# Second attention of a hybrid block: preparation from PSUM, 1 KB part stores without repeats, first stacks loaded between the chunks

## The chip, the core and the metric

The kernel runs on one core of one Trainium2 chip. A core has TensorE (PE; its weight loads are listed apart as PEld), VectorE (DVE), ScalarE (ACT), GpSimd (POOL) and SyncE (SP), which here only issues transfers; 16 DMA engines move the data between device memory and SBUF. The metric is the device time of one execution in microseconds (us), lower is better.

## What is computed

Eight sequences of 256 tokens and width 128 pass four layers, each added to its input after a layer norm: a gated linear attention, a mixture of eight experts with a shared expert, a second attention, and the same mixture again. The change is in the second attention, cut here to its core (16 heads of 8 dims):

```python
Q = (x @ Wq).reshape(B, S, H, dk).transpose(0, 2, 1, 3)
K = (x @ Wk).reshape(B, S, H, dk).transpose(0, 2, 1, 3)
V = (x @ Wv).reshape(B, S, H, dv).transpose(0, 2, 1, 3)
r = _sinusoid_rel_pos(S, dk)
term1 = jnp.einsum('bhqd,bhkd->bhqk', Q, K)
term2 = jnp.einsum('bhqd,kd->bhqk', Q, r)
term3 = jnp.einsum('hd,bhkd->bhk', u, K)[:, :, None, :]
term4 = jnp.einsum('hd,kd->hk', v, r)[None, :, None, :]
scores = (term1 + term3 + _rel_shift(term2 + term4)) / sqrt(dk)
attn = softmax(scores)
out = einsum('bhqk,bhkd->bqhd', attn, V).reshape(B, S, H * dv) @ Wo + bo
```

Since r is made of sines and cosines, the shifted second term is a product of the query, turned by its own position, with fixed position rows. The relative shift gives two forms, one for keys up to the query (lower) and one for keys past it (upper, with the query of the next token).

## The kernel before

The program is written by hand, engine by engine; each engine runs its instructions in order and waits on semaphores. 2048 tokens are worked as 16 tiles of 128, and in the preparation as four **chunks** of 512 tokens (two sequences each).

A score is one matmul in bfloat16 over 96 rows: six products of 8 dims for content and six for position. To keep float32 accuracy each number is cut into three bfloat16 parts (high, middle, low); the products pair parts of query and key (the **stacks**: `qlo`, `qup` of 96 rows, `kst` with 48 rows of keys and 48 of positions, each row 16 heads x 256 tokens). There are two sets of stacks, `par` 0 and 1, for even and odd sequences.

Preparation, for each chunk: PE projects the transposed activations `xT` to query, swapped query and key (line 672); ACT copies each out of PSUM into SBUF (lines 1386 to 1393, `raw`), POOL and DVE turn the query by cosine and sine (lines 1518 to 1523, 1152 to 1158, `rot`), ACT casts the high part (1375), DVE or POOL subtract it (1141, 1533), ACT casts the middle part (1402), DVE or POOL subtract again for the low part (1166, 1528). PE also computes query, next key and two values per token (line 682), from which DVE makes `nsd`, the score of a token with the next one (1127 to 1134), and ACT copies the values (1412).

The parts lie in SBUF with head and dim on partitions (`pb`), and the stacks want product and dim on partitions. The turn goes through device memory: `store_parts(c)` stores a chunk's parts with 6 transfers (query parts in 1 KB runs; key parts three, two and one times over), and `load_stacks(b, par)` loads a sequence's stacks with 13 transfers in 512-byte runs. All of them are issued by SP, in program order, through one helper (line 292). Chunks 0 and 1 are stored, waited for, and stack 0 is loaded with sequence 0; then chunks 2 and 3 are stored, waited for, and stack 1 is loaded with sequence 1. Then a loop loads sequence b + 2 as soon as the scores of sequence b are done.

Each sequence has 8 units of scores (two query tiles, four groups of four heads). A unit is: scores on PE (lines 710 to 734), a masked pick and a maximum on DVE (1193, 1196), exponentials on ACT (1422), transposes on PE (753), copies on ACT (1429), the weighting by values on PE (770). PE waits for a sequence's stack ahead of its first unit (line 698), and ahead of the first of all for the values, line 688.

Of the kernel before, what the change touches and what calls it, by code (L numbers as in the profile page):

```python
# [38 lines left out]
RUNS = [3, 2, 1]  # L39
NPROD = sum(RUNS)  # L40
# [16 lines left out]
C_COS1 = C_LAST + NT  # L57
# [5 lines left out]
W_ALL = W_COL + 5  # L63

# [21 lines left out]
def build_program(nc, x_in, weights, spread_w, consts, rows, positions, row96,  # L86
                  token_ids, clear_row, w1, w2, w3, w1s, w2s, w3s, out, last_phase=4):
    with ExitStack() as ctx:
# [38 lines left out]
        rowb = sb("rowb", [P, 2, D])  # L127
        rpos = sb("rpos", [DH, 2, SEQ])
        rpb = sb("rpb", [DH, 3, SEQ], BF16)
        arena = sb("arena", [P, 24700])  # L130
        used = [0]

        def cut(*shape, dt=F32):
# [4 lines left out]
            assert used[0] <= 24700  # L138
# [23 lines left out]
        slotf, ecmp, eidf = cut(NT), cut(SLOT_TILES, NE), cut(2, SLOT_TILES)  # L162

        used[0] = 0
        vnext = cut(NT, D)
        after_shared = used[0]
        raw = cut(2, 4, CH)
        rot = cut(2, 4, CH)
        after_raw = used[0]
        pb = cut(NC, 12, CH, dt=BF16)  # L170

        used[0] = after_shared
        prT = cut(2, HG, QT * P)
        vring = cut(2, QT, H * VW)
        pr = cut(2, HG, SEQ)
        osb, otok, t4 = cut(2 * HG, P), cut(2, H, 9), cut(2, D)
        assert used[0] <= after_raw
        used[0] = after_raw
        stacks = cut(2, 3, H, SEQ, dt=BF16)
        kst, qlo, qup = stacks[:, :, 0], stacks[:, :, 1], stacks[:, :, 2]  # L180
        vals = cut(NT, D)
# [10 lines left out]
        query_parts = dram("query_parts", [3, 3, P, TOK + P], BF16)  # L192
        key_parts = dram("key_parts", [NPROD, P, TOK], BF16)
# [6 lines left out]
        a_here, ffn_here, b_here, clear_here = [signal(n) for n in ("a_here", "ffn_here", "b_here", "clear_here")]  # L200
        consts_cast, ids_set = signal("consts_cast"), signal("ids_set")
# [51 lines left out]
        b_proj, b_raw = signal("b_proj"), signal("b_raw")  # L253
        b_rot, b_rotp = signal("b_rot"), signal("b_rotp")
        b_hi, b_mid = signal("b_hi"), signal("b_mid")
        b_rest, b_restp = signal("b_rest"), signal("b_restp")
        b_low, b_lowp = signal("b_low"), signal("b_lowp")
        b_parts = [signal(f"b_parts{c}") for c in range(NC)]
        b_pos, b_pos_out = signal("b_pos"), signal("b_pos_out")
        b_tok, b_tokv, b_tokd = signal("b_tok"), signal("b_tokv"), signal("b_tokd")  # L260
        b_tsum, b_nsd = signal("b_tsum"), signal("b_nsd")
# [14 lines left out]

        N_STORE = 3 + len(RUNS)
        N_CONST = 3
        N_BATCH = 4 * len(RUNS) + 1

        def rests(c):

# [554 lines left out]
        def _(dve):  # L837
# [101 lines left out]
            def ffn(f, l, before):  # L939
# [105 lines left out]
                for k in range(KI):  # L1045
                    hidden_step(2, k)
# [639 lines left out]
```

## Time and profile before

| what | us |
|---|---|
| median of 3 runs (650.88 to 651.58) | 651.05 |
| the profiled execution: its own time | 651.45 |
| its span, first to last instruction | 649.6 |
| preparation of the second attention, last columns of `xT` to first scores | 248.1 to 307.7 |
| scores of sequence 0, then the wait for stack 1 | 307.7 to 338.4 |
| scores of sequences 1 to 7 and their outputs | 338.4 to 498 |
| second mixture of experts | 498 to 649.6 |

The busy shares of the page (PE 84%, DVE 63%, ACT 52%, POOL 28%) are averages over stages that wait for different things, so the stages are read one by one. Times below are us from the start of the span. The profiled execution is 0.4 us above the median.

### The profile page before, as it was taken

How to read it: one execution, taken by the hardware profiler on the slowest of the kernel's cores; microseconds unless marked ns; L12 is line 12 of the kernel's file. 1: busy time of each engine (PE TensorE's matmuls, PEld its weight loads, DVE VectorE, ACT ScalarE, POOL GpSimd, SP SyncE). 2: the span in 40 equal slices, each digit the busy share in tenths (PEclk: the TensorE clock that was granted, in tenths of full speed). 3: DMA queues.
4: the chain of work that ended last, by engine and by line, in shares of the span. 5: the costliest groups of instructions: out<-in, count | busy, mean ns of one | idle time of the engine just before them, and what ended most of it. 6: DMA issues, size and time to landing. Idle time of an engine off the chain costs nothing.

```text
span 649.6 us, 13502 instructions
## 1 busy us (share of the span) xinstructions
PE 548.9 (84%) x4042; PEld 363.6 (56%) x4043; DVE 407.6 (63%) x1022; ACT 341.0 (52%) x734; POOL 180.7 (28%) x232
## 2 busy tenths in 40 slices
PE   2988568979999968364859999999997797999997
PEld 2322163545666545254748878778875354566654
DVE  4799774623333274995749999999995472333323
ACT  6311076223333355753648999999996622233331
POOL 0377600451222303763002121211111035133220
PEclk9999877999999996786789999999999799899999
DMA  8950000022111080249893754685200001211104
GB/s 296 343 99 0 1 1 1 26 57 35 35 36 30 10 159 9 105 154 209 232 137 68 116 81 79 90 120 82 41 3 1 1 21 60 36 34 32 35 10 131
DMA packets 79846, 48.95 MB, mean 75 GB/s; under 512 B 10980, under 2 KB 76066, under 8 KB 79804
## 3 DMA queue, kind: packets, MB, share of 16 engines
q1 hardware_dynamic: 77312, 44.26, 32.4%
q0 software_dynamic: 2496, 4.22, 1.9%
q8 instruction: 19, 0.31, 0.2%
q14 instruction: 19, 0.16, 0.1%
HBM read 32.17 MB, written 17.20 MB: 76 GB/s over the span
## 4 chain that ended last, share of the span: by engine, by line
PE 55%; DVE 17%; issue 8%; ACT 8%; SPq 6%; DMA 4%; POOL 1%; DVEq 0%; ACTq 0%; POOLq 0%
PE PS L610 8%; PE PS L753 7%; PE PS L590 6%; PE PS L595 6%; SPq L292 6%; PE PS L770 4%; PE PS L518 4%; PE PS L602 3%; ACT xn L1296 3%; PE PS L525 3%; DVE PS L899 3%; DVE arena L908 2%; PE PS L710 2%; PE PS L530 2%; DVE stats L853 1%
## 5 line engine op out<-in xcount | busy, mean ns | idle before, releaser
L1422 ACT ACTIVATE arena<-PS,nmax 128x256 f32<-128x256 f32 x256 | 101.3, 488 | 17.1 <-DVE nmax L1200 15.7
L1497 POOL DMA_INDIRECT token_out<-arena,slot_ids x46 | 45.2, 983 | 129.4 <-DVE arena L1055 129.4
L1196 DVE TENSOR_REDUCE mxs<-PS 128x4 f32<-128x1024 f32 x64 | 78.4, 1224 | 2.2
L1429 ACT COPY arena<-PS 128x512 f32<-128x512 f32 x128 | 70.8, 625 | 9.1 <-PE PS L753 9.1
L753 PE MATMUL PS<-C,arena 128*128 128x128 f32 x512 | 70.3, 281 | 1.1 <-ACT arena L1429 0.9
L1356 ACT COPY arena<-PS 128x512 f32<-128x512 f32 x46 | 27.0, 586 | 79.4 <-PE PS L602 79.4
L610 PEld LDWEIGHTS PS<-w3t,arena 128*128 128x128 f32 x368 | 44.5, 191 | 34.4 <-issue 34.4
L1055 DVE COPY arena<-PS 128x128 f32 (+1 forms) x46 | 13.4, 292 | 79.8 <-PE PS L610 79.8
L753 PEld LDWEIGHTS PS<-C,arena 128*128 128x128 f32 x512 | 56.5, 143 | 5.8 <-ACT arena L1422 1.0
L1193 DVE COPY_PREDICATED PS<-msk,PS 128x512 f32<-128x512 uint8 x64 | 44.1, 690 | 19.5 <-PE PS L729 8.9
L610 PE MATMUL PS<-w3t,arena 128*128 x368 | 52.6, 286 | 3.2 <-ACT arena L1356 3.2
L1491 POOL DMA_INDIRECT slot_rows<-xn,slotu x32 | 30.9, 966 | 82.7 <-DVE slotu L1019 73.6
L1482 POOL TENSOR_TENSOR arena<-arena 128x512 f32<-128x512 f32 x32 | 40.4, 1266 | 37.8 <-DVE arena L908 34.1
L590 PE MATMUL PS<-w,arena 128*128 x92 | 49.3, 618 | 0.0
L595 PE MATMUL PS<-w,arena 128*128 x92 | 48.0, 604 | 0.0
L1062 DVE TENSOR_TENSOR arena<-arena,PS 128x512 f32<-128x512 f32 x46 | 31.6, 688 | 25.0 <-PE PS L595 18.8
L1351 ACT ACTIVATE arena<-PS 128x512 f32<-128x512 f32 x46 | 27.5, 597 | 36.8 <-PE PS L590 36.8
L518 PEld LDWEIGHTS PS<-w3t,arena 128*128 128x128 f32 x256 | 33.7, 200 | 21.5 <-DVE arena L948 15.4
L431 PE MATMUL PS<-C,xn 128*128 128x128 f32 x80 | 19.6, 392 | 30.9 <-ACT xn L1296 30.9
L770 PE MATMUL PS<-arena 128*32 128x128 f32 x1024 | 41.4, 279 | 0.5 <-DVE arena L1241 0.5
L1343 ACT ACTIVATE arena<-PS 128x512 f32<-128x512 f32 x32 | 18.6, 597 | 44.2 <-PE PS L525 43.0
L518 PE MATMUL PS<-w3t,arena 128*128 128x128 f32 x256 | 37.1, 291 | 4.9 <-DVE arena L948 4.5
(155 smaller groups left out, 1057.8 us busy)
## 6 DMA issues: line engine op xcount, KB each, us to landing
arena<-query_parts SPq DMA_DIRECT2D x32, 192.0 KB
query_parts<-arena SPq DMA_DIRECT2D x12, 384.0 KB, 3.9
w<-w_dram SPq DMA_DIRECT2D x2, 2048.0 KB, 14.3
arena<-query_parts SPq DMA_DIRECT2D x32, 128.0 KB
arena<-key_parts SPq DMA_DIRECT2D x8, 384.0 KB
slot_rows<-crow SPq DMA_DIRECT2D x2, 1483.5 KB, 12.1
arena<-slot_rows SPq DMA_DIRECT2D x46, 64.5 KB, 1.9
w3t<-w_dram SPq DMA_DIRECT2D x8, 256.0 KB, 6.4
```

The costliest lines, as they stand in the source:

```text
L518: ins = nc.tensor.matmul(PS[:, 4, t * P:(t + 1) * P], hT[:, k, t * P:(t + 1) * P], w3t[:, NE, k], start=(k == 0 and t == 0), stop=(k == KI ...
L590: nc.tensor.matmul(PS[:, k % 2], xrT[:, k], w12[:, e, 0:INTER], start=True, stop=True).then_inc(e_gate[f].sem, 1)
L595: nc.tensor.matmul(PS[:, 2 + k % 2], xrT[:, k], w12[:, e, INTER:2 * INTER], start=True, stop=True).then_inc(e_up[f].sem, 1)
L610: ins = nc.tensor.matmul(PS[:, 7, 0:P], ehT[:, k % 2, j * P:(j + 1) * P], w3t[:, e, j], start=(j == 0), stop=(j == KI - 1))
L753: ins = nc.tensor.transpose(PS[:, 5 + a // 2, ((a % 2) * QT + j) * P:((a % 2) * QT + j + 1) * P], pr[:, k % 2, a, j * P:(j + 1) * P], ident)
L770: ins = nc.tensor.matmul(PS[VW * a:VW * (a + 1), 7, 0:P], vring[:, par, j, h * VW:(h + 1) * VW], prT[:, k % 2, a, j * P:(j + 1) * P], star ...
L1193: nc.vector.copy_predicated(main[:, :, qt * P:(qt + 1) * P], msk[:, qt], PS[:, 4].rearrange("p (a j) -> p a j", a=HG)).then_inc(s_pick.sem, 1)
L1196: nc.vector.tensor_reduce(mxs[:, k % 2], main, AX_X, ALU.max).then_inc(s_max.sem, 1)
L1422: nc.scalar.activation(pr[:, k % 2, a], main[:, a], ACT.Exp, scale=SCALE, bias=nmax[:, (k // HG) % 2, h:h + 1]).then_inc(s_exp.sem, 1)
L1429: nc.scalar.copy(prT[:, k % 2, 2 * a:2 * a + 2].rearrange("p a t -> p (a t)"), PS[:, 5 + a])\
L1482: nc.gpsimd.tensor_tensor(zb[:, e], qT[:, bass.ts(c, CH)], hb[:, e % 4], ALU.mult)\
L1497: pool.indirect_dma_start(token_out[:, :], bass.IndirectOffsetOnAxis(ap=slot_ids[:, s:s + 1], axis=0), er[:, s], None, bounds_check=TOK - ...
```

## The change

- Queries, swapped queries and keys stay in PSUM: two sets of four banks, one for even and one for odd chunks. DVE adds the bias and turns them with one instruction that reads PSUM, and subtracts the high part from PSUM. ACT casts the high parts from PSUM. POOL makes every low part and has no other share in it.
- The products for `nsd` are made from the transposed query and key (`prods`), and PE sums them with a matmul against a selector (`dots`).
- Parts are stored once each, four transfers for a chunk, each issued as soon as its low part is there. The upper query is shifted by one token in SBUF, so that its load starts at a whole sequence.
- `load_stacks` takes 22 transfers: 8 of 16 rows, 14 of 8 rows (key parts one product at a time).
- SP stores chunk 0, waits for it, loads stack 0 with sequence 0; then stores chunk 1, waits, loads stack 1 with sequence 1; then stores chunks 2 and 3. Stack 1 lies over the parts of chunks 0 and 1.
- PE projects chunk 0 ahead of the last two transposes of the layer norm. The position parts are made during the first mixture of experts.

```diff
-RUNS = [3, 2, 1]
-NPROD = sum(RUNS)
+QUERY_PART = [0, 1, 0, 1, 0, 2]
+KEY_PART = [0, 0, 1, 1, 2, 0]
+NPROD = len(KEY_PART)
+CONTENT, KEY, LOW, UP = range(4)
...
+        stack_0 = cut(3, H, SEQ, dt=BF16)
+        before_parts = used[0]
+        pb = cut(NC, 12, CH, dt=BF16)
+        used[0] = before_parts
+        stack_1 = cut(3, H, SEQ, dt=BF16)
+        assert used[0] <= before_parts + 2 * 12 * CH // 2
+        stacks = (stack_0, stack_1)
+        kst, qlo, qup = [[stack[:, j] for stack in stacks] for j in range(3)]
...
+        parts = dram("parts", [NC, 4, 3, P, CH], BF16)
...
-                load(query_parts[2].rearrange("c p t -> p c t")[:, :, TOK:TOK + P],
-                     repeated(xT[:, TOK:TOK + P].bitcast(BF16)[:, 0:P], 3), b_pos_out)
+                for r, j in enumerate(KEY_PART):
+                    load(pos_parts[r], rpb[:, j], b_pos_out)
...
+                    for t in range(4):
+                        sp.wait_ge(b_low.sem, b_low.item(4 * c + t))
+                        load(parts[c, t].rearrange("c p t -> p c t"), pb[:, c, 3 * t:3 * t + 3], b_parts[c])
+
+                def stack_constants(par):
+                    load(qup[par][STK:STK + 1], row96[0:1].rearrange("a (h t) -> a h t", h=H), b_stack[par])
+                    load(kst[par][STK:STK + 1], row96[1:2].rearrange("a (h t) -> a h t", h=H), b_stack[par])
+                    load(kst[par][HALF:STK], pos_parts.rearrange("c d (a t) -> (c d) a t", a=1)
                          .to_broadcast([HALF, H, SEQ]), b_stack[par])
-                    load_stacks(par, par)
+
+                def load_stacks(c, par):
+
+                    def part(t, first, count):
+                        return parts[bass.ds(c, 1), t, first:first + count, :, par * SEQ:(par + 1) * SEQ].rearrange(
+                            "a c (d h) t -> (a c d) h t", d=DH)
+
+                    def rows(r0, count):
+                        return slice(r0 * DH, (r0 + count) * DH)
+
+                    turned = ((qlo[par], LOW), (qup[par], UP))
+                    for r0, first, count in ((0, 0, 2), (2, 0, 2), (4, 0, 1), (5, 2, 1)):
+                        src = part(CONTENT, first, count)
+                        for dst in (qlo[par], qup[par]):
+                            load(dst[rows(r0, count)], src, b_stack[par])
+                        for dst, t in turned:
+                            load(dst[rows(NPROD + r0, count)], part(t, first, count), b_stack[par])
+                    for r, j in enumerate(KEY_PART):
+                        load(kst[par][rows(r, 1)], part(KEY, j, 1), b_stack[par])
+
+                sp.wait_ge(ln_var[2].sem, ln_var[2].item(NC - 1))
+                sp.wait_ge(b_pos_out.sem, b_pos_out.moved(NPROD))
+                stack_constants(0)
+                store_parts(0)
+                sp.wait_ge(b_parts[0].sem, b_parts[0].moved(N_STORE))
+                load_stacks(0, 0)
+                store_parts(1)
+                sp.wait_ge(b_parts[1].sem, b_parts[1].moved(N_STORE))
+                stack_constants(1)
+                load_stacks(0, 1)
+                for c in range(2, NC):
+                    store_parts(c)
+                for c in range(2, NC):
+                    sp.wait_ge(b_parts[c].sem, b_parts[c].moved(N_STORE))
...
+                        load_stacks(i, par)
...
+                for c in range(2):
+                    turn_tiles(2, c, lambda n: xn[:, n, 0:D])
+                pe.wait_ge(f_res[0].sem, f_res[0].item(NC - 1))
...
+                project_chunk(0)
+                for c in range(2, NC):
+                    turn_tiles(2, c, lambda n: xn[:, n, 0:D])
+                project_chunk(1)
+                for c in range(2, NC):
+                    values(c - 2)
+                    project_chunk(c)
+                values(NC - 2)
+                for c in range(NC - 1):
+                    dots(c)
+                dots(NC - 1)
+                values(NC - 1)
+                pe.wait_ge(b_tokv.sem, b_tokv.item(2 * NC - 1))
+                pe.wait_ge(b_nsd.sem, b_nsd.item(0))
...
+                if f == 0:
+                    dve.wait_ge(pos_here.sem, pos_here.moved(1))
+                    nc.vector.tensor_copy(rpb[:, 0], rpos[:, 0]).then_inc(b_pos.sem, 1)
...
+                for c in range(NC):
+                    query, other, key, low_ = chunk_banks(c)
+                    rest = rests[:, c % 2]
+                    dve.wait_ge(b_proj.sem, b_proj.item(3 * c + 1))
+                    turn_by(PS[:, low_], other, 4, C_SIN1).then_inc(b_sin.sem, 1)
+                    turn_by(PS[:, other], other, 4, C_SIN2).then_inc(b_sin.sem, 1)
+                    if c >= 2:
+                        dve.wait_ge(b_low.sem, b_low.item(4 * (c - 2) + 1))
+
+                    dve.wait_ge(b_hi.sem, b_hi.item(4 * c + CONTENT))
+                    turn_by(rest[:, 0], query, 3, C_COS1).then_inc(b_cos.sem, 1)
+                    turn_by(rest[:, 1], query, 3, C_COS2).then_inc(b_cos.sem, 1)
+                    for j, bank in enumerate((low_, other)):
+                        dve.wait_ge(b_sin.sem, b_sin.item(2 * c + j))
+                        dve.wait_ge(b_cos.sem, b_cos.item(2 * c + j))
+                        nc.vector.tensor_tensor(PS[:, bank], rest[:, j], PS[:, bank], ALU.add).then_inc(b_turned.sem, 1)
+
+                    dve.wait_ge(b_keyf.sem, b_keyf.item(c))
+                    nc.vector.scalar_tensor_tensor(
+                        out=prods[:, 4 * c:4 * c + 4], in0=PS[:, query].rearrange("p (n t) -> p n t", t=P), scalar=column(2),
+                        in1=keyf[:, c % 2, 1:CH + 1].rearrange("p (n t) -> p n t", t=P),
+                        op0=ALU.add, op1=ALU.mult).then_inc(b_prods.sem, 1)
+                    dve.wait_ge(b_turned.sem, b_turned.item(2 * c + 1))
+                    nc.vector.scalar_tensor_tensor(out=rest[:, CONTENT], in0=PS[:, query], scalar=column(2), in1=pb[:, c, 0],
+                                                   op0=ALU.add, op1=ALU.subtract).then_inc(b_rest.sem, 1)
+                    nc.vector.tensor_tensor(rest[:, KEY], PS[:, key], pb[:, c, 3 * KEY], ALU.subtract).then_inc(b_rest.sem, 1)
+                    if c >= 2:
+                        dve.wait_ge(b_low.sem, b_low.item(4 * (c - 2) + UP))
+                    dve.wait_ge(b_hi.sem, b_hi.item(4 * c + LOW))
+                    nc.vector.tensor_tensor(rest[:, LOW], PS[:, low_], pb[:, c, 3 * LOW], ALU.subtract).then_inc(b_rest.sem, 1)
+                    dve.wait_ge(b_hi.sem, b_hi.item(4 * c + UP))
+                    nc.vector.tensor_tensor(by_seq(rest[:, UP])[:, :, 0:SEQ - 1], by_seq(PS[:, other])[:, :, 1:SEQ],
+                                            by_seq(pb[:, c, 3 * UP])[:, :, 0:SEQ - 1], ALU.subtract).then_inc(b_rest.sem, 1)
+
...
+                            act.wait_ge(b_prods.sem, b_prods.item(c - 2))
+                        nc.scalar.copy(keyf[:, c % 2, 0:CH], PS[:, key]).then_inc(b_keyf.sem, 1)
...
+                        middle(c - 1, LOW)
+                        middle(c - 1, UP)
+                        act.wait_ge(b_tok.sem, b_tok.item(c - 1))
+                        for bank, dst in zip(chunk_banks(c - 1), (vals, vnext)):
+                            nc.scalar.copy(dst[:, 4 * c - 4:4 * c].rearrange("p n d -> p (n d)"), PS[:, bank])\
+                                .then_inc(b_tokv.sem, 1)
...
+                        act.wait_ge(b_turned.sem, b_turned.item(2 * c))
+                        nc.scalar.copy(pb[:, c, 3 * LOW], PS[:, low_]).then_inc(b_hi.sem, 1)
+                        act.wait_ge(b_turned.sem, b_turned.item(2 * c + 1))
+                        nc.scalar.copy(by_seq(pb[:, c, 3 * UP])[:, :, 0:SEQ - 1], by_seq(PS[:, other])[:, :, 1:SEQ])\
+                            .then_inc(b_hi.sem, 1)
+                        middle(c, CONTENT)
+                        middle(c, KEY)
...
+                for c in range(NC):
+                    for t in range(4):
+                        pool.wait_ge(b_mid.sem, b_mid.item(4 * c + t))
+                        nc.gpsimd.tensor_tensor(pb[:, c, 3 * t + 2], rests[:, c % 2, t], pb[:, c, 3 * t + 1], ALU.subtract)\
+                            .then_inc(b_low.sem, 1)
```

The SP queue from the first store of parts (`query_parts`, `key_parts`) to the first loads of stack 0 (`arena<-query_parts`, `arena<-key_parts`); `row_dram` and `pos_parts` are the constant rows of a stack. Before:

```order
L292 DMA query_parts<-arena 128x3x512 x3
L292 DMA key_parts<-arena 128x3x512
L292 DMA key_parts<-arena 128x2x512
L292 DMA key_parts<-arena 128x512
L292 DMA query_parts<-arena 128x3x512 x3
L292 DMA key_parts<-arena 128x3x512
L292 DMA key_parts<-arena 128x2x512
L292 DMA key_parts<-arena 128x512
L292 DMA arena<-row_dram 1x4096 x2
L292 DMA arena<-pos_parts 48x16x256
L292 DMA arena<-key_parts 48x16x256
L292 DMA arena<-query_parts 24x16x256
```

The same place now, from the constants of stack 0 to the stores of chunks 2 and 3:

```order
L299 DMA arena<-row_dram 1x4096 x2
L299 DMA arena<-pos_parts 48x16x256
L299 DMA parts<-arena 128x3x512 x4
L299 DMA arena<-parts 16x16x256 x8
L299 DMA arena<-parts 8x16x256 x14
L299 DMA parts<-arena 128x3x512 x4
L299 DMA arena<-row_dram 1x4096 x2
L299 DMA arena<-pos_parts 48x16x256
L299 DMA arena<-parts 16x16x256 x8
L299 DMA arena<-parts 8x16x256 x14
L299 DMA parts<-arena 128x3x512 x8
```

The loads of stack 0 now stand behind one chunk's stores rather than two, the constants ahead of them, and the stores of chunks 2 and 3 behind the loads of stack 1.

DVE in one chunk of the preparation (chunk 2 before: turn, rests, low parts, next-token scores):

```order
L1152 TENSOR_TENSOR arena<-arena,C 128x512
L1154 TENSOR_TENSOR arena<-arena,C 128x512
L1141 TENSOR_TENSOR arena<-arena 128x512
L1158 TENSOR_TENSOR arena<-arena 128x512
L1141 TENSOR_TENSOR arena<-arena 128x512
L1166 TENSOR_TENSOR arena<-arena 128x512 x3
L1141 TENSOR_TENSOR arena<-arena 128x512
L1127 TENSOR_TENSOR xn<-PS,rowb 128x4x128
L1131 TENSOR_TENSOR xn<-xn,PS 128x4x128
L1134 TENSOR_REDUCE nsd<-xn 128x64
```

DVE in one chunk now (`PS` is PSUM, `W` the bias column, `C` the cosine and sine tables):

```order
L1146 SCALAR_TENSOR_TENSOR PS<-PS,W,C 128x512 x2
L1146 SCALAR_TENSOR_TENSOR arena<-PS,W,C 128x512 x2
L1166 TENSOR_TENSOR PS<-arena,PS 128x512 x2
L1169 SCALAR_TENSOR_TENSOR xn<-PS,W,arena 128x4x128
L1174 SCALAR_TENSOR_TENSOR arena<-PS,W,arena 128x512
L1176 TENSOR_TENSOR arena<-PS,arena 128x512
L1180 TENSOR_TENSOR arena<-PS,arena 128x512
L1182 TENSOR_TENSOR arena<-PS,arena 128x2x255
```

Twelve instructions, nine of them with two operands in SBUF, have become eleven, each with an operand in PSUM.

## Rows read from the trace of the kernel before

**Rows 1.** The page: its first line, and an issue group (KB each, median us to landing).

```profile
span 649.6 us, 13502 instructions
...
query_parts<-arena SPq DMA_DIRECT2D x12, 384.0 KB, 3.9
```

**Rows 2.** The chain that ended last, 224 to 350 us: start, length, what.

```profile
247.46 0.59 ACT xT L1314
...
248.10 3.79 PE PS L672 x4
...
285.81 3.90 DMA key_parts<-arena
...
329.82 8.43 DMA arena<-query_parts
...
338.38 0.39 PE PS L710
```

**Rows 3.** Waits from 228 to 345 us: total, times, longest.

```profile
PE PS L710 <- DMA arena<-query_parts: 7.8, 1, 7.8
```

**Rows 4.** Timeline: start, length, engine, line, work [idle before <- releaser].

```profile
252.63 0.69 DVE L1152 TENSOR_TENSOR arena<-arena,C 128x512 f32<-128x512 f32 x1 [8.20 <-ACT arena L1389]
...
307.72 0.59 PE L729 MATMUL PS<-arena 96*128 96x128 bf16 x4 [5.33 <-DMA arena<-query_parts]
...
309.82 0.70 DVE L1193 COPY_PREDICATED PS<-msk,PS 128x512 f32<-128x512 uint8 x1 [4.15 <-PE PS L712]
```

**Rows 5.** Costliest groups, 248 to 306 us: count | busy us, mean ns | idle before.

```profile
L1166 DVE TENSOR_TENSOR arena<-arena 128x512 bf16<-128x512 f32 x12 | 10.4, 922 | 0.0
L1375 ACT CAST arena<-arena 128x512 bf16<-128x512 f32 x16 | 9.5, 617 | 10.7 <-DVE arena L1158 10.5
...
L1154 DVE TENSOR_TENSOR arena<-arena,C 128x512 f32<-128x512 f32 x4 | 6.3, 1578 | 0.0
...
L1528 POOL TENSOR_TENSOR arena<-arena 128x512 bf16<-128x512 f32 x4 | 6.0, 1492 | 2.4 <-ACT arena L1402 2.4
...
L1386 ACT ACTIVATE arena<-PS,W 128x512 f32<-128x512 f32 x4 | 2.7, 685 | 5.6 <-DVE arena L1166 3.5 <-PE PS L672 2.2
...
L1127 DVE TENSOR_TENSOR xn<-PS,rowb 128x512 f32<-128x512 f32 x4 | 2.7, 682 | 3.5 <-PE PS L682 3.5
```

**Rows 6.** Groups of the first attention, 20 to 80 us, same columns.

```profile
L1482 POOL TENSOR_TENSOR arena<-arena 128x512 f32<-128x512 f32 x32 | 40.4, 1266 | 37.8 <-DVE arena L908 34.1 <-PE PS L468 3.7
...
L899 DVE TENSOR_TENSOR PS<-arena,PS 128x512 f32<-128x512 f32 x32 | 21.2, 672 | 6.1 <-PE PS L458 6.0
```

**Rows 7.** Timeline of the SP queue: start, time taken by the issues, count.

```profile
291.50 11.57 SPq L292 DMA_DIRECT2D arena<-query_parts  x12
...
331.69 14.04 SPq L292 DMA_DIRECT2D arena<-query_parts  x12
...
380.72 0.63 SPq L292 DMA_DIRECT2D arena<-key_parts  x1
381.44 9.69 SPq L292 DMA_DIRECT2D arena<-query_parts  x12
402.04 0.61 SPq L292 DMA_DIRECT2D arena<-key_parts  x1
```

**Rows 8.** Transfers of 380.5 to 397 us, one load of a stack; 40 slices of 0.41 us.

```profile
DMA  0000699999999999989899999999989865655100
...
DMA packets 4000, 1.97 MB, mean 119 GB/s; under 512 B 160, under 2 KB 4000, under 8 KB 4000
```

**Rows 9.** Timeline of PE: first score of sequences 2 and 4.

```profile
361.15 0.27 PE L710 MATMUL PS<-arena 97*128 97x256 bf16 x1
...
403.75 0.27 PE L710 MATMUL PS<-arena 97*128 97x256 bf16 x1
```

**Rows 10.** Rates of the transfers, 280 to 345 us, 40 slices of 1.6 us.

```profile
GB/s 0 0 343 384 379 109 12 254 203 131 119 157 179 98 177 315 373 384 378 379 362 292 79 5 222 249 129 107 106 178 135 136 167 129 152 96 145 141 143 120
```

**Rows 11.** Timeline of DVE in the first mixture of experts.

```profile
133.72 1.33 DVE L948 TENSOR_TENSOR arena<-arena,PS 128x512 f32<-128x512 f32 x2 [2.16 <-ACT arena L1343]
```

More of the change, by code:

```diff
@@ L63 @@
 W_ALL = W_COL + 5
+ARENA = 28200
 class Signal:
@@ L351, in _ @@
                 sp.wait_ge(b_pos.sem, b_pos.item(3))
-                def repeated(part, run):
-                    rows, wide = part.shape
-                    return part.rearrange("p (a t) -> p a t", a=1).to_broadcast([rows, run, wide])
-                first = 0
-                for j, run in enumerate(RUNS):
-                    load(pos_parts[first:first + run].rearrange("c d t -> d c t"), repeated(rpb[:, j], run), b_pos_out)
-                    first += run
-                sp.wait_ge(pad_set.sem, pad_set.item(0))
@@ new lines, in values @@
+                def values(c):
+                    pe.wait_ge(b_rest.sem, b_rest.item(4 * c + 3))
+                    for n in range(4 * c, 4 * c + 4):
+                        for ahead, bank in zip(range(2), chunk_banks(c)):
+                            ins = nc.tensor.matmul(PS[:, bank, n % 4 * D:(n % 4 + 1) * D],
+                                                   xT[:, n * P + ahead:(n + 1) * P + ahead], W[:, W_BV:W_BV + D],
+                                                   start=True, stop=True)
+                    ins.then_inc(b_tok.sem, 1)
@@ new lines, in dots @@
+                def dots(c):
+                    pe.wait_ge(b_prods.sem, b_prods.item(c))
+                    for n in range(4 * c, 4 * c + 4):
+                        ins = nc.tensor.matmul(PS[:, 6, n * H:(n + 1) * H], prods[:, n], C[:, C_SEL:C_SEL + H],
+                                               start=True, stop=True)
+                    ins.then_inc(b_dots.sem, 1)
+                project_chunk(0)
+                for c in range(2, NC):
+                    turn_tiles(2, c, lambda n: xn[:, n, 0:D])
@@ L1373, in attention, with by_seq, middle @@
                 stream_columns(2)
-                def high(c, t):
-                    nc.scalar.copy(pb[:, c, 3 * t], rests(c)[t]).then_inc(b_hi.sem, 1)
+                act.wait_ge(b_edge.sem, b_edge.item(2))
+                def by_seq(ap):
+                    return ap.rearrange("p (b t) -> p b t", t=SEQ)
+                def middle(c, t):
+                    act.wait_ge(b_rest.sem, b_rest.item(4 * c + t))
+                    nc.scalar.copy(pb[:, c, 3 * t + 1], rests[:, c % 2, t]).then_inc(b_mid.sem, 1)
```

295 lines of the change are left out of this document (80 added, 215 removed).

## The prediction

> **What bounds the kernel now.** I read the chain that ended last first, because the busy shares mix stages. From 224 to 350 us it runs through SP's issues and the landings of parts and stacks: columns of `xT` done at 248.05, the last store of chunk 1 landing at 289.7, scores, then the last load of stack 1 landing at 338.25 [rows 2]. PE waits for stacks twice: 5.3 us of idle end with the first scores at 307.7 [rows 4], and 7.8 us with sequence 1's first score at 338.4 [rows 3]. So two things are to be seen: 59.7 us of preparation (248.05 to 307.7), and a second store and load that sequence 0's scores don't cover.
>
> Then the loop. SP begins the load for sequence 4 at 380.72, when a stack comes free, and for sequence 5 at 402.04: 21.3 us for a sequence [rows 7]. Sequence 4 starts at 403.75 [rows 9], so 23.0 us are there for its load; the 13 issues take 10.4 us, and the data ends after some 15.7 us, in slice 38 of [rows 8]. Transfers bound the start, and in the loop they have 7 us to spare.
>
> **Preparation, part by part.** DVE: two operands in SBUF cost 1578 ns where POOL works beside it [rows 5]; one operand in PSUM costs 672 to 682 ns, also beside a POOL that is busy with 1266 ns instructions [rows 5, 6]. All eleven new instructions of a chunk have one in PSUM. The trace has no scalar_tensor_tensor of this size; I take 0.70 us for each (bounds: 0.67, and 0.92 as the low parts [rows 5]), so 7.7 us a chunk and 31 us for four, of the 59.7 that the preparation takes now.
>
> What the end waits for is chunk 0, step by step:
> - PE projects chunk 0 at about 242, ahead of the last transposes. Two such matmuls took 3.8 us at 248.1 [rows 2]; three would be 5.7, which pushes the last transposes and `xT` from 248.05 to about 249.2 (bounds 248.05 and 250.2).
> - ACT casts the first high part, 0.69 [rows 5]: 249.9. DVE has both sine products behind it, and does two cosines, two sums and the products for `nsd`, 5 x 0.70: 253.4, then four rests: 256.2.
> - ACT works in order: three casts and copies of chunk 1 stand ahead of chunk 0's last two middle parts. From the middle key part at 255.4, five instructions of about 0.6 [rows 5]: 258.4.
> - POOL does the last two low parts, 1.25 each (1266 with DVE on PSUM [rows 6]; 1492 is the upper bound [rows 5]): 260.3.
> - The last store, 3.9 us from issue to landing as the median of today's [rows 1]: **264.2**. Before, stores of both chunks landed at 289.7.
>
> The end of the preparation: DVE's four chunks from 249.9 end near 281; four value tiles on PE, two copies on ACT, POOL's vring fill and `nsd_now` bring the first pick to about 286. The four small instructions on the position parts (256 wide, so about half of the 0.67 us of [rows 6], 1.4 us in all) move to a place where DVE idles 2.2 us before its next product [rows 11]: nothing, and 1.4 us without that cover.
>
> **Stacks.** SP issues in order, so everything queues behind the 22 loads. Pitch of an issue: 0.81 in the loop (9.69/12), 0.96 with pauses when the engines are full (11.57/12), 1.17 at worst (14.04/12) [rows 7]. I take 0.81 inside the loop, and outside, where no address is computed, 0.76, between that and the 0.61 to 0.63 of a single issue; bounds 0.62 and 1.17.
>
> Is the data slower than that? Of the 4000 packets of one load, 160 are under 512 B [rows 8]. If each transfer closes with one short packet on each engine that it uses, 48 + 4 x (24, 16, 8) rows make 16 + 4 x (12 + 16 + 8) = 160: so an 8-row load runs on 8 engines. The busiest engines carry 48 + 4 x (32 + 16 + 16) = 304 packets now and 22 x 16 = 352 after the change. 304 took 14.3 us (382.1 to 396.4), 47 ns each; 352 take 16.6, less than the 17.8 us in which 22 loads are issued.
>
> The Trainium skill ("DMA: Bandwidth & Descriptors", on why a DMA increments its semaphore by 16) gives that split as a rule: the largest number up to 16 that divides the slowest dimensions. The trace agrees with its 160. The same page's rules for authors say to coalesce small transfers, and that under 64 KB one pays mostly overhead; the 14 loads of 8 rows are just 64 KB. If that holds in full, it is the slower rival below.
>
> The chain on SP, then:
> - Load 0: 264.2 + 22 x 0.76 = 280.9 issued, 283.4 landed. Tail 2.5 (bounds 2 and the 5.3 of today's loop): an issue puts 16 packets on an engine, 0.75 us, so data keeps up.
> - Stores of chunk 1: behind load 0, 1.5 MB at about 375 GB/s [rows 10]: 287.6. Constants (three issues, some 1.0), load 1: issued 305.3, landed **307.8**. Sequence 0 begins near 286 and occupies PE 22.9 us (307.7 to 338.4 less the wait of 7.8, today), to 309: stack 1 just fits.
> - Stores of chunks 2 and 3: 3.1 MB, 8.4 us: 316.2. Load 2: 22 x 0.81 + 2.5: **336.5**. Sequence 1 ends near 330 to 331. So the wait of 7.8 us at sequence 1 does not vanish, it moves to sequence 2 and is about 6 us.
> - Load 3 is issued by 352 and lands by 355; sequence 3 begins at 336.5 + 22.8 (361.15 - 338.38 after such a wait) = 359: no wait. In the loop a load takes 17.8 + 2.5 = 20.3 of 23.0 us: no wait.
>
> **The sum.** After: sequence 2 begins at 336.5 behind a wait. Before: sequence 1 does so at 338.4, with one sequence more to go, 21.3 us. Gain 338.4 - 336.5 + 21.3 = 23.2. The profiled execution's span is 649.6 [rows 1] and its own time 651.45; the 1.85 us around the span stay, so 628.2; by the median, 0.4 lower, **628**. With pitch p everywhere sequence 2 begins at 285 + 66 p, so a tenth of a microsecond in p is 6.6 us.
>
> **Rivals.**
> - *No wait at sequence 2.* If p is 0.66, load 2 lands at 329, and the scores run from 286 through. Sequence 2 then begins at 330, against 361.15 before: 31 us, 620. For: the quickest issues in the trace are about 0.6. Against: no load averages that. 0.16.
> - *Slow early loads.* p of 0.96, as in the first load today: sequence 2 at 348.6, gain 11 us, 640; in the loop 21.1 + 2.5 is about the 23.0 available, so some sequences lose a little more, up to 645. For: both early loads in [rows 7] have pauses. Against: a load of today puts up to 48 packets on an engine at once, each of the new ones 16. 0.17.
> - *Slower than before.* SP becomes the bound of the loop. The point is p of about 1.02: sequence 2 begins at 352.6, gain 7, and five later sequences take 22.4 + 0.3 us of issues rather than 21.3, and lose 7. With the worst row, 1.17, sequence 2 begins at 362, and five sequences lose 4.7 each: 651.45 + 3 + 23.5 = 678. For: small loads on 8 engines, and the row of 14.04. Against: that row stands where stack 1's data was still moving; the loop's own pitch is 0.81. 0.10.
> - *It changes nothing.* Chunk 0 stored no earlier, because DVE on PSUM is slow: every microsecond of its delay is one of the end, and 23 would have to come from eleven instructions. 0.02.
>
> The likeliest case has 0.55; its own range is 622 to 635 (0.1 us of pitch to either side). The range of 8 in 10 takes in both neighbours, 617 to 645. A difference of 0.2% is 1.3 us, what a measurement of this kernel can tell: faster 0.88, same 0.02, slower 0.10.
>
> **What the next profile shows.** Right: DVE's preparation instructions near 0.7 us; the last store of chunk 0 landed near 264; first score at 284 to 287; no or a short wait at sequence 1, and one of about 6 us at sequence 2, ended by a transfer; 240 short packets in a load; SP's 22 issues in the loop near 17.8 us, done before the next score. Wrong, if the last chunk's preparation and not a stack ends the first wait by much more than 286, if PE waits for a stack in every sequence, or if the second wait is gone.

## The result: slower, 679 us, and the profile after

The changed kernel takes 679.24 us (median of 4 runs, 676.26 to 681.96) against 651.0 before: ratio 1.0436, 95% interval 1.0408 to 1.0464. Forecast were 628 and a gain. The profiled execution has a span of 677.8 us, 28.2 more than [rows 1].

The page first: the span, and of the chain that ended last the shares by engine.

```profile
span 677.8 us, 13551 instructions
...
PE 45%; SPq 16%; DVE 12%; DMA 10%; issue 8%; ACT 7%; POOL 1%; DVEq 0%; ACTq 0%; POOLq 0%
```

A quarter of the chain (SPq and DMA) is SP's issues and transfers. Next the groups of instructions of the preparation (242 to 300 us; busy us, mean ns):

```profile
L1520 POOL TENSOR_TENSOR arena<-arena 128x512 bf16<-128x512 f32 x16 | 18.2, 1160 | 17.5 <-ACT arena L1392 17.5
...
L1146 DVE SCALAR_TENSOR_TENSOR PS<-PS,W,C 128x512 f32<-128x512 f32 x8 | 5.6, 748 | 1.0 <-PE PS L678 1.0
...
L1166 DVE TENSOR_TENSOR PS<-arena,PS 128x512 f32<-128x512 f32 x8 | 5.1, 684 | 0.0
```

DVE's instructions on PSUM take 684 to 748 ns and POOL's low parts 1160, near the 0.70 and 1.25 us taken for them. The chain from 240 to 365 us (start, length, what) shows what came of it:

```profile
258.12 2.72 DMA parts<-arena
260.85 0.72 SPq L299
...
284.46 8.26 DMA parts<-arena
...
321.66 7.74 DMA parts<-arena
...
347.06 15.85 DMA arena<-parts
```

Chunk 0 has landed by 260.85, earlier than the 264.2 of the forecast. From there on every landing is late, most of all the last: 15.85 us from the start of the last issue of a load, at 347.06, to its data. SP's own timeline (start, time of the issues, count):

```profile
260.85 19.01 SPq L299 DMA_DIRECT2D arena<-parts  x22
279.90 5.80 SPq L299 DMA_DIRECT2D parts<-arena  x4
...
293.72 19.31 SPq L299 DMA_DIRECT2D arena<-parts  x22
313.08 9.87 SPq L299 DMA_DIRECT2D parts<-arena  x8
329.91 157.29 SPq L299 DMA_DIRECT2D arena<-parts  x132
```

And PE's timeline, with the idle time ahead of a row and what ended it:

```profile
289.11 0.58 PE L751 MATMUL PS<-arena 96*128 96x128 bf16 x4 [10.25 <-DMA arena<-parts]
...
321.30 0.39 PE L732 MATMUL PS<-arena 97*128 97x256 bf16 x1 [10.13 <-DMA arena<-parts]
...
363.05 0.39 PE L732 MATMUL PS<-arena 97*128 97x256 bf16 x1 [18.75 <-DMA arena<-parts]
...
415.74 0.39 PE L732 MATMUL PS<-arena 97*128 97x256 bf16 x1 [8.49 <-DMA arena<-parts]
```

Sequence 0 starts at 289 in place of 307.7 [rows 4], but by sequence 2 (363.05, against 361.15 in [rows 9]) all of that is gone, and sequence 4 starts 12.0 us later than in [rows 9] (415.74, 403.75). In the list of waits PE lacks a stack in seven of eight sequences (L751 is the first of all), where [rows 3] had one wait of 7.8:

```profile
PE PS L732 <- DMA arena<-parts: 48.7, 6, 18.8
...
PE PS L751 <- DMA arena<-parts: 10.2, 1, 10.2
```

SP is not what is late: load 2 is issued from 329.91 to 349.10, 19.2 us where 17.8 were forecast. The data takes from 329.91 to 362.9, 33 us, and so ends 13.8 us after the issues. The transfers of 329.5 to 364 us, in 40 slices:

```profile
DMA  0048999999999866566565675887788879787786
...
GB/s 0 0 145 148 106 121 96 97 113 91 91 125 91 63 74 48 52 65 48 62 59 50 74 71 58 126 94 46 49 117 74 61 80 71 71 90 110 82 118 66
```

The engines are busy for most of it, and yet move 91 to 148 GB/s while the 16-row loads run, and 48 to 74 in the twelve slices after that, with 8-row loads. Before, a load still moved 96 to 178 in its slow stretches [rows 10].

The waits also cost clock. PE's granted clock in 40 slices, in tenths, before and now:

```profile
PEclk9999877999999996786789999999999799899999
...
PEclk9999778989999999577886996978999799899999
```

Before, it is full (1.00, which is 2.4 GHz) from 342 us to the end of the scores. Now it falls to 0.50 (1.2 GHz) in the waits ahead of sequences 4, 5 and 6 (slices 25, 27 and 28), and the first 3.3 us of sequence 4, from 415.74, still run at 0.50.

### The profile page after: what moved, and what is told of

The parts are those of the page before. It is cut to its first block, busy times and chain, and to the rows that moved or that the text cites. A ratio compares the mean times of both kernels' runs of the same rounds, so it can differ in the third digit from the quotient of the medians.

```text
span 677.8 us, 13551 instructions
## 1 busy us (share of the span) xinstructions
PE 545.8 (81%) x4010; PEld 361.3 (53%) x4011; DVE 389.1 (57%) x1017; ACT 335.0 (49%) x722; POOL 169.9 (25%) x231
## 4 chain that ended last, share of the span: by engine, by line
PE 45%; SPq 16%; DVE 12%; DMA 10%; issue 8%; ACT 7%; POOL 1%; DVEq 0%; ACTq 0%; POOLq 0%
SPq L299 16%; PE PS L612 7%; PE PS L592 6%; DMA arena<-parts 6%; PE PS L597 6%; PE PS L520 4%; PE PS L775 4%; PE PS L604 3%; DMA parts<-arena 3%; ACT xn L1307 3%; PE PS L527 3%; DVE PS L921 3%; PE PS L792 2%; DVE arena L930 2%; PE PS L532 2%
## 5 line engine op out<-in xcount | busy, mean ns | idle before, releaser
L1428 ACT ACTIVATE xT<-PS,nmax 128x256 f32<-128x256 f32 x256 | 100.8, 484 | 25.1 <-DVE nmax L1211 24.4
L775 PE MATMUL PS<-C,xT 128*128 128x128 f32 x512 | 72.9, 289 | 1.0 <-ACT arena L1435 0.9
L732 PE MATMUL PS<-arena 97*128 97x256 bf16 x128 | 29.9, 310 | 48.7 <-DMA arena<-parts 48.7
L775 PEld LDWEIGHTS PS<-C,xT 128*128 128x128 f32 x512 | 59.8, 149 | 5.0 <-ACT xT L1428 1.0
L592 PE MATMUL PS<-w,arena 128*128 x92 | 48.8, 613 | 0.0
L597 PE MATMUL PS<-w,arena 128*128 x92 | 47.1, 593 | 0.0
L1362 ACT ACTIVATE arena<-PS 128x512 f32<-128x512 f32 x46 | 27.5, 597 | 35.6 <-PE PS L592 35.6
L732 PEld LDWEIGHTS PS<-arena 97*128 97x128 bf16 x128 | 14.0, 110 | 52.6 <-issue 47.2
```

Of the source, the lines that this page charges most:

```text
L592: nc.tensor.matmul(PS[:, k % 2], xrT[:, k], w12[:, e, 0:INTER], start=True, stop=True).then_inc(e_gate[f].sem, 1)
L597: nc.tensor.matmul(PS[:, 2 + k % 2], xrT[:, k], w12[:, e, INTER:2 * INTER], start=True, stop=True).then_inc(e_up[f].sem, 1)
L775: ins = nc.tensor.transpose(PS[:, 5 + a // 2, ((a % 2) * QT + j) * P:((a % 2) * QT + j + 1) * P], pr[:, k % 2, a, j * P:(j + 1) * P], ident)
L1428: nc.scalar.activation(pr[:, k % 2, a], main[:, a], ACT.Exp, scale=SCALE, bias=nmax[:, (k // HG) % 2, h:h + 1]).then_inc(s_exp.sem, 1)
```

## Experiments

The question: why does data go at such rates? The first theories were ROWS (few rows of SBUF written at a time), ENGINES (few DMA engines used) and PITCH (how far apart the pieces lie in device memory); later ones are named in the expectations, each with the time that it asks for. Ratios are to runs of the kernel before on the same chip.

**The old stores and loads with the rest of the change** (`e1_old_transfers`).

```diff
-        parts = dram("parts", [NC, 4, 3, P, CH], BF16)
+        query_parts = dram("query_parts", [3, 3, P, TOK + P], BF16)
+        key_parts = dram("key_parts", [NPROD, P, TOK], BF16)
...
+                    load(kst[par][0:HALF], tokens(key_parts.rearrange("c (d h) t -> (c d) h t", d=DH)), b_stack[par])
...
+                        for run in RUNS:
+                            load(dst[par][r0:r0 + run * DH],
+                                 tokens(query_parts[t, 0:run].rearrange("c (d h) t -> (c d) h t", d=DH)), b_stack[par])
```

> The new preparation with the transfers of before: key parts stored three, two and one times, 13 loads for a stack of 48, 24, 16 and 8 rows, in the new order on the queue. ROWS and PITCH: loads as before, 15 to 20 us, and 622 to 634 us, since chunk 0 is stored some 28 us earlier. ENGINES: the busiest engines carry 304 packets instead of 352, so loads shorten by 14 percent only, to 27 us, and the time is 655 to 670 us.

635.11 us, ratio 0.9781 (0.9748 to 0.9813). That is 1 us above the range of ROWS and PITCH and far from that of ENGINES. The preparation and the new order gain; the 22 loads with their stores lose some 44 us against the old 13 with theirs.

**Another pitch in device memory** (`e1_row_pitch`): rows of a part 1152 bytes apart in place of 1024.

```diff
-        parts = dram("parts", [NC, 4, 3, P, CH], BF16)
+        parts = dram("parts", [NC, 4, 3, P, CH + 64], BF16)[:, :, :, :, 0:CH]
```

> The changed kernel with rows of the part store 1152 bytes apart instead of 1024, all else the same. PITCH: loads of a stack fall from some 31 us to 20 and the time to 625 to 640 us. ENGINES and ROWS: no change, 675 to 683 us.

681.21 us, 1.0511 (1.0453 to 1.0569), beside 1.0436 for the change itself: no gain. PITCH falls.

**Five loads of 48 rows** (`e1_48_rows`): each kind of part is stored as its six products, with 12 stores a chunk.

```diff
+                    for dst, half, t in ((kst, 0, KEY), (qlo, 0, CONTENT), (qup, 0, CONTENT), (qlo, 1, LOW), (qup, 1, UP)):
+                        load(dst[par][half * HALF:(half + 1) * HALF],
+                             parts[bass.ds(c, 1), t, :, :, par * SEQ:(par + 1) * SEQ].rearrange(
+                                 "a c (d h) t -> (a c d) h t", d=DH), b_stack[par])
```

> Parts stored in all six products (12 stores, 3.1 MB a chunk instead of 1.5), so that a stack is loaded with 5 transfers of 48 rows on 16 engines; the new preparation and its order on the queue. ROWS: loads at some 290 GB/s, 7 us, stores of a chunk 8 us; no wait for a stack after the first score near 286, so 612 to 624 us. ENGINES: each engine carries 240 packets instead of 352, 21 us for a load, 632 to 648 us. PITCH: the 1 KB pitch stays, no faster than 95 GB/s, 20 us for a load, 632 to 650 us.

635.53 us, 0.9785 (0.9747 to 0.9823), in the ranges of ENGINES and of PITCH. But PE waits for stacks only at sequences 0, 1 and 2, never later in the loop, and longest (12.9 us) at sequence 2, whose load stands behind the doubled stores of chunks 2 and 3:

```profile
PE PS L727 <- DMA arena<-parts: 15.9, 2, 12.9
```

So the time of this run does not tell how fast its loads are; the next ones do.

**Loads alone** (`e1_transfers_alone`, `e2_transfers_alone`): kernels of transfers only.

> Only transfers: loads from device memory in 512-byte runs, all other work left out (the output is the input). Twelve tests, each waited for before the next; rows x 16 runs, run pitch in device memory, destination rows fixed or moving. Theory ENGINES (an 8-row load uses 8 of 16 engines, and nothing else matters): 48, 24 and 16 rows all near the 130 to 150 GB/s of today's loop or above, whatever the pitch, and 8 rows half of it. Theory ROWS (what counts is how many destination rows a load has, some 6 GB/s for each row): about 290, 145, 96 and 48 GB/s for 48, 24, 16 and 8 rows, at every pitch. Theory PITCH (the 1 KB pitch of the new part store collides in device memory): every test with 1 KB pitch near 95 GB/s or below, also 48 rows, and the tests with 1152, 4096 and 4352 bytes clearly faster at the same 16 rows.

> Nothing is computed; twelve groups of loads from a DRAM area are timed one after another, each waited for: 8 and 16 rows always to the same rows of SBUF, with the 16 heads of a row 1 KB apart in DRAM (512 B pieces) and then next to each other (a row is 8 KB in one run); 24, 48 and 96 rows; and 16 rows that move on by 48 or by 16 rows from load to load. In the first such run 16 rows that stayed gave 82 GB/s, 16 that moved 110, 24 rows 151 and 48 rows 142. Theory PIECES: a row takes in one 512 B piece per 100 to 130 ns, whatever its size, so with a row in one run the rate of 8 and 16 rows rises by 2 or more, to over 80 and 160 GB/s. Theory ROW BYTES: a row of SBUF takes in some 5 GB/s however it is cut, so both layouts give 41 and 82 GB/s, and only moving to other rows helps.

From the first packet of a group to its last: 8 rows 45 to 51 GB/s, 16 rows 86 to 88, 24 rows (on 12 engines) 149, 48 rows 141 to 147, 96 rows 208. 16 rows that move on by 16 from load to load give 114 to 122, by 48 113; 8 rows that move on by 8 give 67; other pitches, with 16 rows that move on, 121 to 127. So 12 engines (24 rows) move more than 16 (16 rows), and ENGINES falls. ROWS, which asked for 290 at 48 rows, does not hold past 24. With each row in one run of 8 KB, 8 rows rise from 51 to 59 and 16 from 88 to 116: PIECES, which asked for twice as much, falls as well, though piece size counts for something.

**Rows in one run of 8 KB, in the kernel** (`e2_by_sequence`): the parts lie by sequence in device memory, and a chunk is stored with eight transfers in place of four.

```diff
-        parts = dram("parts", [NC, 4, 3, P, CH], BF16)
+        parts = dram("parts", [BATCH, 4, 3, P, SEQ], BF16)
```

> The changed kernel with the parts in DRAM by sequence: eight stores a chunk in 512 B pieces in place of four in 1 KB pieces, and each stack row then lies in DRAM as one run of 8 KB; 22 loads as before. Theory PIECES: data no longer follows the issues by 16 us, a load is the 17 us of its 22 issues plus 2 to 5, so the kernel is at 625 to 645 (stores cost SP some 3 us more a chunk). Theory ROW BYTES: the loads stay at 33 us for a sequence, 676 to 690.

652.75 us, 1.0011 (0.9984 to 1.0038). It lies between the theories, as in the loads alone: the loss is made good, no gain is left, and PE still waits.

**Only the keys as before** (`e3_keys_48`): one load of 48 rows for six of 8, with the keys stored as six products (nine stores a chunk).

```diff
-                    for r, j in enumerate(KEY_PART):
-                        load(kst[par][rows(r, 1)], part(KEY, j, 1), b_stack[par])
+                    load(kst[par][0:HALF], key_parts[bass.ds(c, 1), :, :, par * SEQ:(par + 1) * SEQ].rearrange(
+                        "a c (d h) t -> (a c d) h t", d=DH), b_stack[par])
```

> The changed kernel with the keys alone as before: stored as six products, and loaded as 48 rows in one load in place of six loads of 8 rows; the 16 query loads stay. By the rates of the loads alone (8 rows 51 GB/s, 16 rows 88, 48 rows 148) a sequence's load falls from 14 x 1.28 + 8 x 1.49 = 29.9 us to 8 x 1.28 + 8 x 1.49 + 2.65 = 24.8, measured 33 before the edit, so some 28 after it; each of the five later sequences gains about 5 us, 650 to 662. If six 8-row loads cost no more than their 8 engines at the old 47 ns a packet, 672 to 682.

660.47 us, 1.0148 (1.0101 to 1.0194), in the range worked out from the loads alone.

**The same number of rows, further apart** (`e3_spread_rows`): the loads alone again.

```diff
-                    sp.dma_start(dst[first:first + rows, j], src).then_inc(sems[i], 16)
+                    sp.dma_start(dst[0:rows * step:step, j], src).then_inc(sems[i], 16)
```

> Nothing is computed; loads alone again, all in 512 B pieces from 1 KB apart and always to the same rows of SBUF: 16 rows that lie next to each other, then every second, third and sixth row; 8 rows with steps 1, 2, 4 and 12; 24 rows with steps 1 and 4; 48 with steps 1 and 2. Theory ROW BYTES: what counts is how many rows are written, so 16 rows give 86 to 88 GB/s and 8 rows 45 to 51 at every step. Rival SPREAD: what counts is how far the rows that are written at the same time lie apart, since 48 rows (each engine three rows further on) gave 141 to 148 and 96 rows 209; then 16 rows with step 3 give some 140 and with step 6 some 200.

This run decided. The transfers of five groups, one after the other: 16 rows with steps 1, 2 and 3, 8 rows with steps 1 and 2:

```profile
DMA packets 3264, 1.57 MB, mean 95 GB/s; under 512 B 192, under 2 KB 3264, under 8 KB 3264
...
DMA packets 3264, 1.57 MB, mean 185 GB/s; under 512 B 192, under 2 KB 3264, under 8 KB 3264
...
DMA packets 3256, 1.57 MB, mean 132 GB/s; under 512 B 192, under 2 KB 3256, under 8 KB 3256
...
DMA packets 1627, 0.78 MB, mean 45 GB/s; under 512 B 96, under 2 KB 1627, under 8 KB 1627
...
DMA packets 1629, 0.79 MB, mean 93 GB/s; under 512 B 96, under 2 KB 1629, under 8 KB 1629
```

Every second row doubles the rate, to what SP can issue (12 loads in 8.4 us), with 27 to 30 ns a packet in place of 113 to 126 (means over the middle half of a group). ROW BYTES falls; SPREAD has the direction, but its order of steps 2 and 3 is wrong. The short packets, 96 for 12 loads of 8 rows, are 8 each: the split over 8 engines was right.

**The same 22 loads to every second row, in the kernel** (`e4_even_rows`; `e4_even_mixed` keeps the order of the loads). Only the place of a product's rows in the stacks moves, and that of its position rows with it.

```diff
+FIRST_ROW = [0, 16, 1, 17, 32, 33]
...
+                def lines(r, count, half=0):
+                    first = half * HALF + FIRST_ROW[r]
+                    return slice(first, first + 2 * count * DH - 1, 2)
```

> The changed kernel with the same parts, stores and 22 loads of 8 and 16 rows, but the rows of a stack in another order: each load writes every second row, first all loads of even rows, then all of odd rows. If neighbouring rows are what the changed kernel loses on, a load is the 17 us of its issues plus a few, 3 to 5 us for the first and second wait remain, and it comes to 622 to 640, as the prediction had for the change itself. If the loss lies in the number of loads or in the few rows of each, 670 to 685.

> As the run before, with the loads of even and odd rows in the order of the changed kernel, in turn by groups of four and one by one for the keys. Theory PARITY: where two loads in flight write even and odd rows they disturb each other again, so it lies between, 635 to 665. NEIGHBOUR within a load only: the same as the run before within 1%.

624.26 us, 0.9601 (0.9575 to 0.9627), and 623.76, 0.9585 (0.9562 to 0.9608). This is the cause: with stores, loads and bytes as they were, 55 us of the 679 go. PARITY between loads falls, since the order does not matter. SP's load 2, then PE's first score of sequence 2, in `e4_even_rows`:

```profile
313.55 17.89 SPq L300 DMA_DIRECT2D arena<-parts  x22
```

```profile
333.86 0.39 PE L735 MATMUL PS<-arena 97*128 97x256 bf16 x1 [7.51 <-DMA arena<-parts]
```

Data lands 2.4 us after the last issue (forecast 2.5), sequence 2 begins at 333.9 (336.5), and its wait of 7.5 us (about 6) is the only one for a stack in the whole kernel.

**Which rows disturb each other** (`e4_parity`, `e5_gaps`, `e6_ports`).

> Nothing is computed; loads alone, 512 B pieces. Twelve loads each: 16 rows next to each other; 16 rows two apart from row 0; the same from rows 0 and 1 in turn; from rows 0 and 33 in turn; from rows 0 and 32 in turn; four apart from 0 and 1 in turn; five apart; 8 rows next to each other; 8 rows two apart; the same from 0 and 1, 0 and 16, 0 and 17 in turn. Theory PARITY: what is slow is an even and an odd row written at the same time, so five apart is slow (80 to 135 GB/s for 16 rows), turns of even and odd loads are slower than turns of even loads, wherever the rows lie. Rival NEIGHBOUR: only rows side by side disturb each other, so five apart is as fast as two apart (185, the rate of the issues), and so are turns from 0 and 33.

> Nothing is computed; loads alone, 512 B pieces, always to the same rows. 8 rows that are 1, 3, 5, 6, 7, 9, 11 and 15 rows apart, then 16 rows 3, 4, 5 and 7 apart. So far gaps 2, 4, 6 and 12 gave 27 ns a packet, gap 1 gave 109 to 128, gap 3 78 and gap 5 27. Theory NEAR: only rows closer than some four disturb each other if one is even and one odd, so gaps 5 and up all give 27 ns, and gap 3 some 78 with 8 rows too. Rival ODD: odd gaps disturb in general and gap 5 was an exception, so 7, 9, 11 or 15 give 50 ns or more as well.

> Nothing is computed; loads alone, four slots a row (32 KB a row in 512 B pieces). 4 rows that are 1, 4, 8, 16 and 32 apart, 2 rows 1, 4, 32 and 64 apart, 8 rows 4, 8 and 16 apart. Theory PORTS: four aligned rows share one port, and so do rows 32 apart but not 64 apart; a port passes some 25 GB/s (8 neighbouring rows gave 45 to 51, 16 gave 86 to 95). Then 4 rows give about 25 GB/s at gap 1, twice that at gaps 16 and 32, and the engines' own rate (4 engines at 27 ns a piece, some 76) at 4 and 8; 2 rows give 25 at gaps 1 and 32, and 38 at 4 and 64. Theory NEAR: only rows closer than four disturb each other, so every gap of 4 or more gives the engines' rate, 76 for 4 rows and 38 for 2.

`e4_parity`: 16 rows five apart give 171, turns from rows 0 and 1, 0 and 33, 0 and 32 give 187 to 192: parity falls. `e5_gaps`: 8 rows are fast at every gap from 3 on (90 to 98, SP's rate); 16 rows give 121 at gap 3, 169 at 4, 175 at 5, 197 at 7: ODD falls too. In `e6_ports`, 4 rows with gaps 1, 4, 16 and 32, then 2 rows with gaps 32 and 64:

```profile
DMA packets 1040, 0.52 MB, mean 24 GB/s; under 512 B 16, under 2 KB 1040, under 8 KB 1040
...
DMA packets 1036, 0.52 MB, mean 75 GB/s; under 512 B 15, under 2 KB 1036, under 8 KB 1036
...
DMA packets 1039, 0.52 MB, mean 46 GB/s; under 512 B 16, under 2 KB 1039, under 8 KB 1039
...
DMA packets 1040, 0.52 MB, mean 48 GB/s; under 512 B 16, under 2 KB 1040, under 8 KB 1040
...
DMA packets 520, 0.26 MB, mean 22 GB/s; under 512 B 8, under 2 KB 520, under 8 KB 520
...
DMA packets 518, 0.26 MB, mean 41 GB/s; under 512 B 7, under 2 KB 518, under 8 KB 518
```

PORTS fits each, NEAR does not: rows 32 apart are slow, rows 64 apart are not.

**The other wait** (`e2_old_early`, `e2_by_sequence_early`, `e3_48_early`, `e4_even_early`): in four kernels the load for sequence 2, which needs chunk 1 only, goes ahead of the stores of chunks 2 and 3, and the load for sequence 3 no longer waits until they have landed.

```diff
+                next_stacks(1, 0)
                 for c in range(2, NC):
                     store_parts(c)
+                next_stacks(1, 1)
```

> The new preparation with the old stores and 13 loads (which ran at 635), and the load for sequence 2 now ahead of the stores of chunks 2 and 3 on SP: it needs chunk 1 only. Theory: what is left above 620 in that kernel is the wait of 10.4 us at sequence 2 and most of 4.9 at sequence 3, both from the load standing behind stores; so 618 to 626. Rival: sequence 2's load is no earlier, because stack 0 comes free late or the transfers of load 1 are still moving; 630 to 636.

> Both edits together on the changed kernel: parts by sequence, and the load for sequence 2 ahead of the stores of chunks 2 and 3. Under PIECES 615 to 630, the best of the four if 22 issues fit into the 21.3 us of a sequence. Under ROW BYTES 670 to 690, since the loop's loads stay the bound.

> Five loads of 48 rows for a stack and twelve stores a chunk (which ran at 635.5), with the load for sequence 2 ahead of the stores of chunks 2 and 3. If the 12.9 and 3.0 us that the tensor engine waited for stacks 2 and 3 go, 616 to 622, less than the 625.5 of the old loads with the same edit, as its first load also landed earlier. Rival: the 24 stores of chunks 2 and 3 now stand ahead of the load for sequence 3 and move the wait there, 622 to 632.

> Even and odd rows apart, and the load for sequence 2 ahead of the stores of chunks 2 and 3 as in the fastest kernels so far. If both causes are right, the wait at sequence 2 goes as well: 612 to 624, at or below the 621.5 of the 48-row loads. Otherwise 665 to 685.

625.54 us (0.9617; 0.9582 to 0.9651), from 635.11. 645.49 (0.9902; 0.9873 to 0.9930), from 652.75: between PIECES and ROW BYTES once more. 621.48 (0.9580; 0.9542 to 0.9618), from 635.53. And **614.52 us** with every second row (0.9457; 0.9433 to 0.9481), from 624.26: the fastest, 36 us under the kernel before and 65 under the change. Its span and chain:

```profile
span 612.1 us, 13486 instructions
...
PE 62%; DVE 17%; issue 9%; ACT 8%; DMA 1%; POOL 1%; DVEq 0%; ACTq 0%; SPq 0%; POOLq 0%
```

SP has left the chain, and PE waits for no stack at all.

## Why the prediction was wrong

- **Preparation, chunk by chunk: right in its steps, and 3.4 us pessimistic.** Instruction times as above; PE's three projections took 2.8 us (242.24 to 245.05) in place of 5.7, and the last store landed in 2.72 in place of 3.9. With fast loads (`e4_even_rows`) what follows comes out near the forecast too: first scores at 281.8 (about 286), 624.26 us (628).
- **SP's issues: right where data keeps up.** The 22 issues of load 2 took 19.2 us (329.91 to 349.10), forecast 17.8; the first two loads 19.0 and 19.3, forecast 16.7; the later ones 18.7 to 26.7. In `e4_even_mixed`, where only the rows differ, the same issues take 15.2 to 17.9, so the excess comes from the data.
- **The step that failed is "data keeps up", with its tail of 2.5 us.** It gave each of the 352 packets on the busiest engines the 47 ns of the old load, so 16.6 us. That mean is from a load that had one transfer of 48 rows and four of 24 beside its smaller ones; the new one has only 8 and 16 rows, next to each other, where a packet takes 110 to 128 ns in the runs of loads alone. From the rates alone (65.5 KB at 48 GB/s, 131 KB at 90) 22 loads are 14 x 1.37 + 8 x 1.46 = 30.8 us; 33.0 were measured for load 2, 28 for load 0. So load 2's tail behind its issues was 13.8 us in place of 2.5. The engines were counted rightly; they were not the bound.
- **What that did.** Stack 0 was 5.7 us late (289.1, forecast 283.4), the stores of chunk 1 queued behind its data (landed 292.7, forecast 287.6), stack 1 13.5 us late (321.3, 307.8), stack 2 26.4 (362.9, 336.5). So the 24.7 us by which sequence 2 was to start earlier became 1.9 later. In the loop a load no longer fits into a sequence: by sequence 7 the kernel is 29.8 us behind (497.30, against 467.55 before), and 28.2 at its end. Of the 27.9 lost between sequences 2 and 7, 19.8 are the waits at sequences 4 to 7. The other 8.1 are slower work, which the forecast allowed for only once, after the wait at sequence 2: sequences 4, 5 and 6 took 24.0, 23.3 and 23.1 us at a mean granted clock of 0.89 to 0.91, where the same three took 21.5, 21.1 and 21.2 at 1.00 before.
- **The rivals.** "Slower than before" gave 678, by a wrong mechanism: it let SP's pitch (the time from one issue to the next) be the bound, from 1.02 us on. The pitch was 0.87 in load 2 and 0.85 to 1.21 in the loads behind it, but 0.69 to 0.82 in `e4_even_mixed`: here SP was held up by the data, and the data still ended long after the issues. That 678 stands so near the 679 is luck. The sign and size came from data that no rival priced. The prediction's sentence that small loads pay "mostly overhead" pointed the right way for the wrong reason: the same 22 loads are fast when their rows lie apart.
- **The rule that was missed.** In `e6_ports` four neighbouring rows take in 24 GB/s together, two neighbours 26, and two rows 32 apart 22. The Trainium skill ("SBUF — State Buffer", "Door 1: The DMA port swizzle") states it: 16 ports, four aligned rows on one, rows 32 apart on the same and rows 64 apart on another, 27.2 GB/s each, and 104 GB/s measured for rows 0 to 15. The runs agree with the map and, with pieces of 512 bytes, come to 4 to 19% below its rate. An estimate from that page, 2 ports for 8 rows and 4 for 16, is 14 x 1.20 + 8 x 1.20 = 26.5 us a load, over the 23.0 us that a sequence has, and 16.9 us for the old 13 loads: it would have pointed to slower.

How far the rule carries: taking 25 GB/s for a port and the port with most rows as the bound,

| rows written | most rows on a port | by the rule, GB/s | measured |
|---|---|---|---|
| 8, gap 1 | 4 | 50 | 45 to 51 |
| 16, gap 1 | 4 | 100 | 86 to 95 |
| 16, gap 3 | 3 | 133 | 121 to 132 |
| 24, gap 1 | 4 | 150 | 149 |
| 48, gap 1 | 8 | 150 | 141 to 147 |
| 4, gap 16 or 32 | 2 | 50 | 46, 48 |
| 8, gap 8 or 16 | 2 | 100 | 82, 80 |
| 16, gap 4 or 5 | 2 | 200 | 169, 172 to 175 |
| 24, gap 4 | 2 | 300 | 191 |
| 48, gap 2 | 4 | 300 | 218 |
| 96, gap 1 | 8 | 300 | 208 |

The last five lines fall 12 to 36% short of the rule; what bounds them is open.

The old 13 loads come to 19.3 us by the measured rates and took some 15. A likely reason, not tried in the kernel, is that loads in flight at the same time on other ports overlap, as the 16 rows that moved on did (113 to 122 in place of 86 to 95). How much the order of loads could give in that way was not tried.

## What to carry to other kernels

A transfer's price is set by the SBUF rows it writes, and not only by its bytes, packets and engines: eight neighbouring rows took four times as long a packet as eight rows two apart. A time per packet carries over to another load only if the rows are the same kind; where a small load must stay small, choose the order of rows so that it writes every second one or every fourth, but not rows 16 or 32 apart: 4 rows gave 75 GB/s at gap 4, and 46 and 48 at gaps 16 and 32. And look on the issuing queue for a load that stands behind stores it doesn't need: 7 to 14 us here in four kernels.

## What the runs showed of the hardware that was not expected

- 8 and 16 rows at gap 1: 110 to 128 ns a packet of 512 bytes (means over the middle half of a group); at gap 2: 27 to 30 ns, with SP's issues (0.7 us each) as the bound.
- 12 engines on 24 rows moved 149 GB/s, 16 engines on 16 rows 86 to 95.
- In runs of 8 KB four neighbouring rows took in more: 16 rows 116 GB/s, with 1202 ns for most packets, so 27 GB/s for four rows (4 x 8192 bytes / 1202 ns); the first packets of a group were shorter, which lifts its mean.
